# Turning and output projection by image, with tokens ordered ahead of the transposes, splits moved to GpSimd, and a new item order

**Profiler page.** One profiled execution on the slowest core, in us unless ns is written; L12 is line 12 of the kernel. 1 busy time (PEld: TensorE's weight loads), 2 busy tenths in 40 slices (PEclk: granted clock), 3 DMA queues, 4 the chain that ended last, 5 costly groups with the idle time before them and its releaser, 6 DMA issues.

```text
span 248.4 us, 7668 instructions; the slowest of 8 cores (244.5 to 248.4 us)
## 1 busy us (share of the span) xinstructions
PE 208.4 (84%) x3374; PEld 157.7 (63%) x3374; DVE 181.9 (73%) x409; ACT 102.6 (41%) x210; POOL 4.8 (2%) x14
## 2 busy tenths in 40 slices
PE   0038999968889868997799979878999999999994
PEld 0026888746765746854576865465567888677883
DVE  7368978977568584689854973897153868987884
ACT  2218896235553067833238645216774110200000
POOL 5000000000000000100000000000000000000000
PEclk9999999995589999999799999999999999999999
DMA  6899100050000000000000000000000000000010
GB/s 85 266 260 347 33 4 0 3 162 15 3 3 3 4 5 3 0 5 3 0 3 3 4 0 3 3 3 4 3 3 0 3 21 3 21 21 21 21 46 21
DMA packets 6257, 8.74 MB, mean 35 GB/s; under 512 B 1492, under 2 KB 4944, under 8 KB 5968
## 3 DMA queue, kind: packets, MB, share of 16 engines
q1 hardware_dynamic: 5488, 7.80, 11.0%
q10 hardware_dynamic: 576, 0.43, 0.6%
q0 software_dynamic: 160, 0.02, 0.1%
HBM read 7.20 MB, written 1.05 MB: 33 GB/s over the span
## 4 chain that ended last, share of the span: by engine, by line
PE 63%; DVE 19%; issue 5%; ACT 4%; SPq 3%; DMA 3%; DVEq 0%; ACTq 0%
PE p L1022 34%; DVE lm L946 6%; PE p L1060 4%; PE p L1437 3%; DVE res L723 3%; PE p L1038 3%; DMA w_raw<-in_w_all 3%; PE p L1419 3%; SPq L374 3%; PE p L1369 2%; PE p L1353 2%; PE p L1449 2%; ACT split_buf L592 2%; PE p L1404 1%; DVE st L675 1%
## 5 line engine op out<-in xcount | busy, mean ns | idle before, releaser
L723 DVE SCALAR_TENSOR_TENSOR res<-p,gates,res 128x256 f32<-128x256 f32 x64 | 30.5, 483 | 7.1 <-PE p L1022 4.5
L592 ACT ACTIVATE split_buf<-p 128x768 f32<-128x768 f32 x32 | 24.2, 807 | 26.3 <-PE p L1419 22.5
L946 DVE TENSOR_REDUCE lm<-p 128x4 bf16<-128x1024 f32 (+1 forms) x24 | 27.9, 1217 | 8.0 <-PE p L1265 8.0
L1022 PE MATMUL p<-w_h,s_h 128*128 128x256 f32 (+1 forms) x80 | 26.1, 327 | 0.7 <-DVE lm L946 0.5
L1022 PE MATMUL p<-w_h 128*128 128x512 f32 x64 | 25.5, 399 | 0.0
L1022 PE MATMUL p<-w_l,s_h 128*128 128x256 f32 (+1 forms) x80 | 25.5, 319 | 0.0
L1022 PE MATMUL p<-w_h,s_l 128*128 128x256 f32 (+1 forms) x80 | 25.4, 317 | 0.0
L1022 PE MATMUL p<-w_h,w_l 128*128 128x512 f32 x64 | 25.0, 391 | 0.0
L1022 PE MATMUL p<-w_l,w_h 128*128 128x512 f32 x64 | 25.0, 390 | 0.0
L1022 PEld LDWEIGHTS p<-w_h,s_h 128*128 128x128 f32 x80 | 16.4, 204 | 3.0 <-issue 1.0
L1022 PEld LDWEIGHTS p<-w_l,s_h 128*128 128x128 f32 x80 | 16.3, 204 | 1.0
(11 more groups left out here) (206 smaller groups left out, 401.9 us busy)
## 6 DMA issues: line engine op xcount, KB each, us to landing
w_raw<-in_w_all SPq DMA_DIRECT2D x2, 1024.0 KB, 12.6
w_raw<-in_w_all SPq DMA_DIRECT2D x2, 512.0 KB, 10.1
res<-in_x_nat SPq DMA_DIRECT2D x2, 512.0 KB, 6.3
out<-res SPq DMA_DIRECT2D x8, 128.0 KB, 1.7
w_raw<-in_w_all SPq DMA_DIRECT2D x2, 384.0 KB, 9.0
ring<-in_x_chan SPq DMA_DIRECT2D x1, 512.0 KB, 11.6
ow<-in_x_chan SPq DMA_DIRECT2D x1, 256.0 KB, 3.4
ow<-in_x_chan ACTq DMA_DIRECT2D x1, 256.0 KB, 8.9
```

What stands on the lines that cost most here:

```text
L592: act.activation(ring_l[:, 2 * (m % 2) + s], pb[b][:].rearrange("p (h c) -> p h c", h=2)[:, :, 0:384], ACT.Exp).then_inc(free[b], 1)
L723: v.scalar_tensor_tensor(res[i][:, t, :], pb[b][:, D * k:D * k + D], gates[i][:, 4, t, e:e + 1], res[i][:, t, :], ALU.mult, ALU.add).then_ ...
L946: v.tensor_reduce(dst, src, AX.X, ALU.max).then_inc(free[b], 1)
L1022: o = pe.matmul(dst, lhs[a](k), rhs[b](k), start=first and n == 0, stop=n == len(terms) - 1, skip_group_check=not first)
```

**Starting point.**

- median of 2 runs: 252.07 us (250.77 to 253.38)
- the profiled execution: 250.22 us, span of its slowest core 248.4 us
- busy in the span: TensorE, VectorE, ScalarE, GpSimd: 208.4, 181.9, 102.6, 4.8 us
- padding matmuls, L1038: 50, 13.3 us
- plain copy of 1024 columns, ScalarE L542: 1.02 us
- plain subtraction of 1024 columns, VectorE L912: 1.22 us
- the projection's products on the chain, L1022 x24 from 81.30 us: 2.84 us
- WOt.1's subtractions on the chain, L1008 x18 from 116.82 us: 2.25 us
- the experts' weight splits, VectorE L736 x2 from 138.02 us: 4.48 us
- GpSimd subtraction of 256 columns on 32 partitions, L421: 0.73 us

**Task.**

```python
x = x + _L0_conv_ref(_gn(x), ...)                 # x: (32, 16, 16, 256)
t = _to_tokens(x)                                 # 256 tokens an image
t = t + _L1_attn_ref(_ln_t(t), w_qkv, w_out)
t = t + _L1_ffn_ref(_ln_t(t), gate_w, gate_b, expert_w, expert_b)

# _L0_conv_ref: shifted 8x8 windows, 16 heads of 16
xs = jnp.roll(x, (-SHIFT, -SHIFT), axis=(1, 2))
xw = windows(xs)                                  # (B * nW, 64, D)
q, k, v = xw @ Wq.T, xw @ Wk.T, xw @ Wv.T + bv
logits = normed(q) @ normed(k).T * scale + 16.0 * sigmoid(bias)
o = softmax(where(mask, -inf, logits)) @ v
z = roll(unwindow(o @ Wo.T + bo), (SHIFT, SHIFT))

# _L1_attn_ref: causal attention, 16 heads of 16
qkv = x @ w_qkv
attn = softmax(where(causal_mask, mask_value, q @ k.T * DIM_HEAD ** -0.5))
return (attn @ v) @ w_out

# _L1_ffn_ref: 8 experts, the top 2 by gate
gates = softmax(x @ gate_w.T + gate_b)
expert_out = einsum("bsh,eoh->bseo", x, expert_w) + expert_b
return (selected * top_gates[..., None]).sum(axis=2)
```

**Change tried.**

- WOt: the tokens get their image order ahead of the transposes (three copies of ScalarE for a tile in Wv, and the columns that the transposes write), so the 18 pieces are gone.
- WOt, L1t, LOt, E1a: the transposes go tile by tile, and ScalarE's copy and VectorE's subtraction go image by image (two halves).
- WOp, LOp: projection, residual add and `bn_stats` go image by image; the statistics are in these items now.
- Layer norm: ScalarE's seed reads the variance with the epsilon as its bias; a Newton step has three operations for four.
- Weight splits P2 to P4 (low parts) move from VectorE to GpSimd, in pieces of 256 columns, and wait on semaphores of their own.
- New item order on all engines; `FILL` has 31 padding matmuls for 50. (The vector and scalar lists are left out below.)

```diff
-        G2a.0 G2b.0 G2a.1 T1.0 G2b.1 T2.0 G3a.0 G3b.0 G3c.0 G3d.0 G3a.1 G3b.1 T3.0 T4.0 G4q.0 G4k.0 G3c.1 M0.0 M1.0 M2.0
-        M3.0 T6.0 Mr.0 G3d.1 Ws0.0 Ws1.0 Wv0.0 Ws2.0 Ws3.0 Wv1.0 G4q.1 Wt0.0 G4k.1 Wv2.0 Wv3.0 Wt1.0 Wt2.0 Wt3.0 M0.1
-        M1.1 WOt.0 M2.1 M3.1 WOp.0 Mr.1 Ws0.1 Ws1.1 Ws2.1 L1t.0 Wv0.1 Wv1.1 Ws3.1 Wt0.1 Wt1.1 L2.0 LM1a.0 Wv2.1 LM1b.0
-        Wv3.1 Wt2.1 Wt3.1 LM1c.0 LM2a.0 WOt.1 LM1r.0 S10.0 LM2b.0 LM2c.0 WOp.1 S11.0 S12.0 V10.0 V11.0 S13.0 LM2r.0
-        V12.0 L1t.1 V13.0 S20.0 LT1.0 L2.1 LM1a.1 S21.0 LM1b.1 S22.0 V20.0 V21.0 S23.0 V22.0 LM1c.1 V23.0 LT2.0 LM2a.1
-        LOt.0 LM1r.1 LM2b.1 LM2c.1 LOp.0 S10.1 LM2r.1 S11.1 S12.1 V10.1 V11.1 E1a.0 S13.1 V12.1 E1b.0 S20.1 E1c.0 V13.1
-        S21.1 S22.1 V20.1 V21.1 X0.0 S23.1 V22.1 E2t.0 LT1.1 V23.1 E2s.0 LT2.1 X1.0 LOt.1 X2.0 LOp.1 X3.0 X4.0 X5.0
-        E1a.1 X6.0 E1b.1 E1c.1 X0.1 X7.0 E2t.1 X1.1 E2s.1 X2.1 X3.1 X4.1 X5.1 X6.1 X7.1
+        G2a.0 T1.0 G2b.0 G2a.1 G2b.1 T2.0 G3a.0 G3b.0 G3c.0 G3d.0 G3a.1 G3b.1 G3c.1 T3.0 G4q.0 G4k.0 T4.0 G3d.1 M0.0
+        M1.0 M2.0 M3.0 T6.0 Mr.0 Ws0.0 Ws1.0 Ws2.0 Wv0.0 Wv1.0 Ws3.0 Wt0.0 G4q.1 G4k.1 Wt1.0 Wv2.0 Wv3.0 M0.1 Wt2.0
+        Wt3.0 M1.1 M2.1 WOt.0 M3.1 WOp.0 Mr.1 Ws0.1 Ws1.1 L1t.0 L2.0 LM1a.0 Wv0.1 LM1b.0 Wv1.1 LM1c.0 Ws2.1 Wt0.1 Wt1.1
+        LM1r.0 Ws3.1 S10.0 LM2a.0 Wv2.1 S11.0 LM2b.0 Wv3.1 Wt2.1 Wt3.1 LM2c.0 S12.0 V10.0 V11.0 LM2r.0 WOt.1 V12.0 S13.0
+        WOp.1 S20.0 V13.0 S21.0 S22.0 V20.0 L1t.1 V21.0 S23.0 LT1.0 L2.1 LM1a.1 V22.0 LM1b.1 V23.0 LT2.0 LM1c.1 LOt.0
+        LM2a.1 LOp.0 LM1r.1 S10.1 S11.1 S12.1 V10.1 V11.1 E1a.0 S13.1 V12.1 LM2b.1 V13.1 LM2c.1 E1b.0 LT1.1 LM2r.1 S20.1
+        S21.1 V20.1 S22.1 E1c.0 V21.1 S23.1 X0.0 E2t.0 V22.1 V23.1 E2s.0 LT2.1 X1.0 LOt.1 X2.0 LOp.1 X3.0 X4.0 E1a.1
+        X5.0 E1b.1 X6.0 E1c.1 X7.0 X0.1 E2t.1 X1.1 E2s.1 X2.1 X3.1 X4.1 X5.1 X6.1 X7.1
     """,
     "scalar": """
-        P1.0 P2.0 G2b.0 T2.0 P3.0 G2b.1 G3a.0 G3b.0 G3c.0 G3d.0 T2x.0 G3n.0 G3a.1 G3b.1 G4q.0 G4k.0 G3c.1 Mr.0 G3d.1
-        Ws0.0 Ws1.0 G3n.1 Wv0.0 Ws2.0 Ws3.0 Wv1.0 G4q.1 Wv2.0 G4k.1 Wv3.0 WOt.0 Mr.1 L1n.0 Ws0.1 Ws1.1 L1t.0 Ws2.1 Wv0.1
...
     """,
     "gpsimd": """
-        P3.0 E0.0
+        P2.0 P3.0 P4.0 P5.0 E0.0
...
-FILL = {("M0", 0): 3, ("M1", 0): 3, ("M3", 0): 2, ("Ws1", 0): 3, ("M3", 1): 16, ("Ws1", 1): 2, ("Ws2", 1): 2, ("Wt3", 1): 2, ("LM1b", 0): 4, ("LM2a", 0): 2, ("S10", 0): 4, ("S12", 0): 1, ("LM1c", 1): 2, ("LM2b", 1): 2, ("S12", 1): 2}
...
@@ -350,17 +353,6 @@
         CONSTS, LATER = 7, 8
...
         block = ctx.enter_context(nc.Block())
-        def image_order(ps, dst):
-            for img in range(2):
-                for tp in range(2):
-                    a = (2 * img + tp) * P
-                    for w, wr, wc, rows, cols, r0, c0 in pieces(tp):
-                        src = ps[:].rearrange("p (c t) -> p c t", c=CT)[:, :, a + NW * w:a + NW * w + NW].rearrange(
-                            "p c (r w) -> p c r w", w=WIN)[:, :, wr:wr + rows, wc:wc + cols]
-                        yield src, dst[:].rearrange("p c (b r w) -> p c b r w", b=2, w=SIDE)[
-                            :, :, img, r0:r0 + rows, c0:c0 + cols]
...
+            def split_weights(n, done):
+                k, (a, b) = W_CHUNKS[n]
+                pool.wait_ge(w_high, n + 1)
+                for c in range(a, b, D):
+                    if c == W_LQK:
+                        pool.tensor_scalar(raw[k][:, c:c + D], raw[k][:, c:c + D], DH ** -0.5, None, ALU.mult).then_inc(q_scaled, 1)
+                        pool.wait_ge(q_scaled, k + 1)
+                    o = pool.tensor_tensor(w_l[:, k, c:c + D], raw[k][:, c:c + D], w_h[:, k, c:c + D].bitcast(F32), ALU.subtract)
+                o.then_inc(done, 1)
             def run(phase, i):
-                if phase == "P3":
+                if phase in ("P2", "P3", "P4"):
+                    done = {"P2": w_low_out, "P3": w_low_causal, "P4": e_low}[phase]
+                    n = 2 * (int(phase[1]) - 1)
...
                         act.activation(w_h[:, k, a:b], raw[k][:, a:b], ACT.Copy).then_inc(w_high, 1)
-            def rsqrt_seed(step, phase, i, ready, value, seed, src, mid, dst):
+            def rsqrt_seed(step, phase, i, ready, value, seed, src, mid, dst, eps=0.0):
                 wait(act, ready, value)
-                act.activation(mid, src, ACT.Ln).then_inc(S["a_step"], 1)
+                act.activation(mid, src, ACT.Ln, bias=eps).then_inc(S["a_step"], 1)
                 wait(act, S["a_step"], at("a_step", phase, i, step))
...
                     wait(act, full[b], c + 1)
-                    for w in range(2):
-                        o = act.activation(oT[:, t % 2].rearrange("p (g w q) -> p g w q", g=4, w=2)[:, :, w],
-                                           pc[b][:, w, 0:256].rearrange("p (g q) -> p g q", q=NW), ACT.Copy)
+                    for w, wc, cols, c0 in ((0, 0, WIN, SHIFT), (1, 0, SHIFT, SIDE - SHIFT), (1, SHIFT, SHIFT, 0)):
+                        o = act.activation(oT[:, t % 2].rearrange("p (g r c) -> p g r c", g=4, c=SIDE)[:, :, :, c0:c0 + cols],
+                                           pc[b][:, w, 0:256].rearrange("p (g r c) -> p g r c", g=4, c=WIN)[:, :, :, wc:wc + cols], ACT.Copy)
                     o.then_inc(free[b], 1)
...
                 if phase == "WOt":
                     b, c = BUF["WOt", i, 0]
-                    wait(act, full[b], c + 1)
-                    for src, dst in image_order(pb[b], s_h[i]):
-                        o = act.activation(dst, src, ACT.Copy)
-                    o.then_inc(S["c_oh"], 1)
+                    for img in range(2):
+                        if img == 0:
+                            wait(act, S["turn_half"], at("turn_half", "WOt", i, 1))
+                        else:
+                            wait(act, full[b], c + 1)
+                        own = slice(256 * img, 256 * img + 256)
+                        act.activation(s_h[i][:, :, own], pb[b][:, 512 * img:512 * img + 512].rearrange("p (c t) -> p c t", c=CT), ACT.Copy).then_inc(S["c_oh"], 1)
...
-                for n in chunks:
-                    k, (a, b) = W_CHUNKS[n]
-                    v.wait_ge(w_high, n + 1)
-                    if a == W_LQK:
-                        v.scalar_tensor_tensor(w_l[:, k, a:a + D], raw[k][:, a:a + D], DH ** -0.5,
-                                               w_h[:, k, a:a + D].bitcast(F32), ALU.mult, ALU.subtract)
-                        a += D
-                    v.tensor_tensor(w_l[:, k, a:b], raw[k][:, a:b], w_h[:, k, a:b].bitcast(F32), ALU.subtract).then_inc(w_low, 1)
+            v.memset(ln_eps[:], LN_EPS).then_inc(eps_ready, 1)
             v_step = S["v_step"]
-            def stats(phase, i, n, groups, mv):
-                for k in range(4):
-                    v.bn_stats(st6[:, k, :], groups[k]).then_inc(v_step, 1)
-                wait(v, v_step, at("v_step", phase, i, n + 4))
-                v.memset(carrier[:], 0.0)
-                for k in range(4):
-                    o = v.bn_aggr(mv[:, k, :], st6[:, k, :])
-                    if phase == "G1":
-                        o.then_inc(S["gn_mean"], 1)
-                    else:
-                        o.then_inc(v_step, 1)
             def newton(phase, i, n, seed, val, y0, tmp, dst):
                 wait(v, S[seed], at(seed, phase, i, 1))
-                v.tensor_tensor(tmp, val, y0, ALU.mult).then_inc(v_step, 1)
+                v.scalar_tensor_tensor(tmp, val, -0.5, y0, ALU.mult, ALU.mult).then_inc(v_step, 1)
                 wait(v, v_step, at("v_step", phase, i, n + 1))
                 v.tensor_tensor(tmp, tmp, y0, ALU.mult).then_inc(v_step, 1)
                 wait(v, v_step, at("v_step", phase, i, n + 2))
...
-                v.tensor_scalar(tmp, tmp, -0.5, 1.5, ALU.mult, ALU.add).then_inc(v_step, 1)
+                v.scalar_tensor_tensor(dst, tmp, 1.5, y0, ALU.add, ALU.mult).then_inc(v_step, 1)
                 wait(v, v_step, at("v_step", phase, i, n + 3))
-                v.tensor_tensor(dst, y0, tmp, ALU.mult).then_inc(v_step, 1)
-                wait(v, v_step, at("v_step", phase, i, n + 4))
-            def layernorm(phase, i, src, var, seed, norm):
-                stats(phase, i, 0, [src[:, t, :] for t in range(NT)], mv)
-                wait(v, v_step, at("v_step", phase, i, 8))
-                v.tensor_scalar(sn[:, 2], mv[:, :, 1], LN_EPS, None, ALU.add).then_inc(S[var], 1)
-                newton(phase, i, 8, seed, sn[:, 2], sn[:, 4], sn[:, 5], sn[:, 6])
+            def layernorm(phase, i, added, var, seed, norm):
+                wait(v, v_step, at("v_step", added, i, 5))
+                v.memset(carrier[:], 0.0)
                 for t in range(NT):
-                    v.tensor_scalar(work[i][:, t], src[:, t, :], mv[:, t, 0:1], sn[:, 6, t:t + 1],
+                    v.bn_aggr(mv[:, t, :], st6[i][:, t, :]).then_inc(S[var], 1)
+                wait(v, S[var], at(var, phase, i, 4))
```

(148 more changed lines are left out.)

55 lines of the change are left out of this document (31 added, 24 removed).

**Predicted.** It took TensorE as busiest after 21 us, with gains on the chain of waits between 55 and 126 us: 3 + 1 + 2.6 + 1 = 7.6 us, partly offset by extra copies; from 252.07 us to 245.5 us, range 239 to 251.5.

**Outcome.** The edit saved 1.4% of the run time.

The changed kernel took 247.87 us (median of 11, 246.99 to 249.18) beside 251.64 us of the kernel before in the same comparison: ratio 0.9855, 95% interval 0.9822 to 0.9888, so 1.45% or about 3.7 us faster. Forecast were 245.5 us, 6.6 us less than the 252.07 us known then. Of the three outcomes, over 2% faster had been given 0.62 and within 2% had been given 0.32; the second is what came. In some executions of every kernel the cores of one die run at a lower clock and take longer (272.82 us for one of the kernel before), and the ratios leave these out. The profiled execution has a slowest core of 246.0 us.

The account below looks back on a forecast made before the run.

Parts of the forecast that it names:

- the four terms of the sum: Savings: first pair's padding and splitting 3 us, second pair's splitting 1, earlier add and statistics 2.6, earlier turning 1; sum 7.6.
- The move of the splits is worth nearly nothing, and GpSimd is early enough.: Experts' splits, 4.48 us of VectorE in a TensorE-bound stretch: nearly no gain; GpSimd needs 12 us for them, early enough.
- the way to be slower: New order with 31 padding matmuls brings a second slow stretch and GpSimd's splits hold VectorE up: 257 us; slower had 0.06.
- The 16 padding matmuls go, and the splitting gets shorter: 3 us.: First pair's window output: 3.61 us of padding leaves the chain, copy and subtraction overlap image by image; 3 us together.
- Add and statistics from the first half: 1.3 us in each of two pairs.: Before the normalisation: residual add and statistics begin with the projection's first half; 1.3 us less in each of two pairs.
- Turning the second pair's window output, 1 us, and turning tiles while others are normalised, 1 us.: Second pair's splitting, only VectorE's 2.25 us on the chain: 1 us less; first tiles turned during normalising: 1 us.
- The clock is the open term, 2 to 3 us either way.: TensorE ran at 0.66 of full speed in 55 to 75 us; a shorter or additional slow stretch shifts 2 to 3 us.

**Why the prediction was right in direction and range, and where its sum missed.**

The changed kernel took 247.87 us for 251.64 us (ratio 0.9855, 0.9822 to 0.9888); forecast were 245.5 us within 239 to 251.5 us, so the time lies inside and the way is right, but the gain was 3.7 us where the sum had 7.6 us and the forecast 6.6 us, and the likeliest outcome named, over 2% faster with 0.62, did not come. The range held although three of the four terms of the sum did not come out in the changed kernel: part of the agreement is luck.

In what follows, places are counted from the first query/key/value product of each core and are medians of the eight cores; the key copy is VectorE's copy of a pair's causal keys out of PSUM.

**The main cause.** The new code and the new order, with only the smaller splits on GpSimd, shorten the median core by about 5.8 us, and the experts' weight splits on GpSimd take about 3.3 us of it back. The kernel ended at 226.7 us before, at 224.2 us changed, and at 221.0 and 220.8 us with only the experts' low splits put back on VectorE. With those put back the whole took 0.9822 (0.9759 to 0.9885) and 0.9758 (0.9691 to 0.9825) of the kernel before. The difference is 3.3 us in the traces and 0.8 and 2.4 us by these ratios. That is not cleared up; the kernel before itself took 251.64 us in the changed kernel's comparison and 250.16 us in the first of the other two, so steps of 1.5 us lie between the comparisons.

**"The move of the splits is worth nearly nothing, and GpSimd is early enough."** This step failed. The prediction priced when GpSimd is done, not what it does to VectorE meanwhile; it named that hold-up only as the way to be slower. The experts' splits were early enough (done at 92.58 us, needed by products from 184 us on). But while GpSimd's 20 subtractions ran, the four normalising operations of the first pair took 2.98 us for 1.38 us, two Newton operations 0.65 us each for 0.16 us, and the four masked products behind them 4.08 us for 2.49 us. With the experts' splits moved off GpSimd, or started later, all of these were back at their old length. The first pair's key copy, 77.0 us after the first product in the changed kernel, came at 75.0 us with a later start and at 73.5 us with the splits on VectorE, where 4.48 us of VectorE lay under TensorE's products and cost nothing that shows. How much of the 3.3 us is this waiting and how much the lower clock that came with it (below) was not separated.

The Trainium skill (SBUF — State Buffer, "Who interferes with whom") says that a VectorE instruction with two SBUF inputs and a GpSimd one that reads SBUF exclude each other, the later one waiting in full. The trace agrees in this: Newton and masked products, with two SBUF inputs, were held; the subtractions that read PSUM took 0.69 us with and without GpSimd beside them, and the statistics, with one SBUF input, 0.75 us for two beside GpSimd and 0.76 us without. It goes beyond it in two things: the normalising operations, which read one SBUF tensor, were held as well, and one addition on 4 columns was held for 7.54 us, longer than ten subtractions of GpSimd.

**"The 16 padding matmuls go, and the splitting gets shorter: 3 us."** The splitting did get shorter, 4.45 us to 1.94 us, but the term was mis-sized. The first pair's residual add came 2.1 us earlier, and about 1.4 us of that is that it now starts after 12 of 24 products, which the next term also counts. That leaves about 0.7 us for the 3 us at this place. The padding did not go from the chain, it moved: 8 matmuls (1.73 us) and 5 (2.12 us) stand on it elsewhere, and its share of the chain is 3.5% of 246.0 us for 3.0% of 248.4 us. In the old order with the old padding the same new code moved the residual add by 1.1 us only, with 4.79 us from the start of the padding to the projection's products for 4.84 us before: the padding had hidden the splitting in 18 pieces. With the pieces put back into the changed kernel the residual add came 0.8 us later and the median core ended 2.6 us later, in one execution.

**"Add and statistics from the first half: 1.3 us in each of two pairs."** The add now begins behind 12 products for 24, which is 1.4 us, and the way from it to the first normalising operation, 4.6 us before at all four projections, had to stay at 4.6 us for the whole gain. It did so only behind the second pair's causal attention; behind the first pair's it was 5.0 us, and behind the window output 5.7 us in both pairs. In the first pair GpSimd took 1.1 of the 1.4 us: with the experts' splits off it the way was 4.6 us. In the second pair it was not GpSimd, as the way was 5.7 us with the splits on VectorE too: VectorE stood idle for 1.58 us (0.51 us before) until ScalarE had the starting value of the inverse square root, since the new order gives ScalarE 1.51 and 0.60 us of copies for the causal attention ahead of it. That stretch is not on the chain of the slowest core any more, so a gain in it would not have shown.

**"Turning the second pair's window output, 1 us, and turning tiles while others are normalised, 1 us."** In the second pair the splitting took 1.94 us and left the chain, but the residual add behind it came 4.3 us later than before (108.8 us for 104.5 us) in the new order, and 3.8 us earlier (100.7 us) with the new code in the old order; what this term is worth by itself was not measured. From the first pair's first normalising operation to the end of its eight transposes it took 2.6 us before, 3.7 us in the changed kernel and 1.9 us with the experts' splits on VectorE: 0.7 us of the 1 us are there, and GpSimd took more than that back.

**What the sum left out.** The new order takes the first pair's causal products ahead of the second pair's window work: the first pair's key copy came 4.2 us earlier than before and the second pair's 4.9 us later, where the new code in the old order had 1.4 and 2.5 us earlier. That kernel, the new code in the old order, ended at 223.7 us and took 0.9897 (0.9848 to 0.9945). So with the splits on GpSimd the order bought nothing on the median core (224.2 us). GpSimd's 16 subtractions for the experts lay behind the first pair's layer norm in the old order (95.0 to 107.7 us on one core) and beside it in the new one. With them on VectorE new order and code together end at 221 us. How the old order would do with those splits on VectorE was not tried.

**"The clock is the open term, 2 to 3 us either way."** The slow stretch of 55 to 75 us stayed, at a clock of 0.65 to 0.80 on the eight cores for 0.66 to 0.77 before. A second one came on some cores only:

```profile
core 0: 246.0 us, clock 0.917
core 1: 242.7 us, clock 0.958
core 2: 243.4 us, clock 0.951
core 3: 246.0 us, clock 0.938
```

Cores 0 and 3 ran at 0.62 and 0.63 in 106 to 126 us, core 1 at 1.00, and they were the slowest of the execution. Over 12 executions of the changed kernel, the 17 of 96 core spans with a mean clock under 0.94 had a median of 245.7 us, the other 79 one of 243.6 us. Yet this does not explain the missing gain: slowest and median core are 2.1 us apart now and were 2.4 us apart before (9 executions of the kernel before), where no core span was under 0.94. In 75 to 90 us, with TensorE waiting for the layer norm, the clock was 0.78 to 0.89 on all cores and 1.00 before; with the experts' splits on VectorE it was 1.00 on five of eight.

**What to carry to other kernels.**

Work moved to an idle GpSimd was not free for VectorE here while both read SBUF: look which VectorE operations lie beside it, and put it beside those that read PSUM, or leave it on VectorE under a stretch that TensorE bounds. Before counting padding as removed, look where the new padding stands on the chain, and what real work the old one hid. Where cores start at different times, count places from a common event of each core, since the time of the slowest core alone hides differences of 1 to 3 us.

**What the runs showed of the hardware.**

- VectorE can be held much longer than one GpSimd instruction: an addition on 128x4 took 7.54 us beside back-to-back GpSimd subtractions of 0.7 us and ended with the last of them, on one core of eight in one execution. In the layer norm and masked products of the changed kernel's profile held operations took 0.32 to 1.02 us each.
- Not only operations with two SBUF inputs are held: the normalising one reads one SBUF tensor and two scalars per partition, and took 2.98 us for four beside GpSimd and 1.38 us without.
- GpSimd itself lost little: 0.75 us a subtraction of 256 columns in the changed kernel (14.91 us for 20) beside VectorE's held work, and 0.71 us for 4 (2.85 us) in the run without the experts' splits. It lost more early on: two of them took 3.41 us at 25.12 us, beside a reciprocal and casts of VectorE.
